# Two attentions of a decoder: the heads' outputs packed into 256 rows before the output projection

## What was changed

The 16 output rows of each head are moved from `oT` into `oc`, 256 rows in two tiles of 128, by eight transfers a batch: even groups go to the lower 64 partitions, odd groups to the upper. The reciprocals are spread over these rows alone, in eight transfers in place of four, and GpSimd multiplies two tiles of 512 columns in place of four. The projection contracts two tiles, with the plain transposed weights.

```diff
-        self.terms = terms or (lambda par, k: [(self.oT[:, par, h, k * P:(k + 1) * P], self.woP[:, h, :])
-                                               for h in range(HG)])
+        self.terms = terms or (lambda par, k: [(self.oc[:, c, k * P:(k + 1) * P], self.wo[:, c, :])
+                                               for c in range(KC)])
...
-            self.woP = mem.sb("woP", [P, HG, D])
+            self.wo = mem.sb("wo", [P, KC, D])
+            self.oc = mem.sb("oc", [P, KC, S])
...
-            self.spread = mem.sb("spread", [P, HG * S])
+            self.spread = mem.sb("spread", [P, KC, S])
...
+        for a in range(2):
+            for j in range(HPG):
+                at = a * (P // 2) + j * DK
+                pool.dma_start(self.oc[at:at + DK, :, :],
+                               self.oT[j * VT:j * VT + DK, par, :, :].rearrange("p (c a) t -> p a c t", a=2)[:, a, :, :])\
+                    .then_inc(self.oc_moved, 16)
         pool.wait_ge(self.inv_ready, b + 1)
...
-        for j in range(HPG):
-            pool.dma_start(self.spread[j * VT:(j + 1) * VT, :], self.inv_dram[j:j + 1, :].to_broadcast([VT, HG * S]))\
-                .then_inc(self.inv_spread, 16)
-        pool.wait_ge(self.inv_spread, b * (16 * HPG) + 16 * HPG)
-        o = self.oT[:, par, :, :].rearrange("p h t -> p (h t)")
-        pool.tensor_tensor(o, o, self.spread[:, :], ALU.mult).then_inc(self.o_scaled, 1)
+        for a in range(2):
+            for j in range(HPG):
+                at = a * (P // 2) + j * DK
+                row = self.inv_dram[j:j + 1, :].rearrange("j (c a t) -> j a c t", a=2, t=S)[:, a, :, :]
+                pool.dma_start(self.spread[at:at + DK, :, :], row.to_broadcast([DK, KC, S])).then_inc(self.inv_spread, 16)
+        pool.wait_ge(self.oc_moved, b * (32 * HPG) + 32 * HPG)
+        pool.wait_ge(self.inv_spread, b * (32 * HPG) + 32 * HPG)
+        pool.tensor_tensor(self.oc[:, :, :], self.oc[:, :, :], self.spread[:, :, :], ALU.mult).then_inc(self.o_scaled, 1)
...
-        w = np.zeros((H, 2 * DK, D), f)
-        w[:, :DK] = a[n + "_Wo"].T.reshape(H, DK, D)
-        o[n + "_WoP"] = w.reshape(2 * D, D)
+        o[n + "_WoT"] = np.ascontiguousarray(a[n + "_Wo"].T)
```

More of the change, by code:

```diff
@@ L268, in __init__ @@
         self.has_bo, self.factor, self.row = bo is not None, factor, row
-        self.terms = terms or (lambda par, k: [(self.oT[:, par, h, k * P:(k + 1) * P], self.woP[:, h, :])
-                                               for h in range(HG)])
+        self.terms = terms or (lambda par, k: [(self.oc[:, c, k * P:(k + 1) * P], self.wo[:, c, :])
+                                               for c in range(KC)])
         if heads:
-            self.woP = mem.sb("woP", [P, HG, D])
+            self.wo = mem.sb("wo", [P, KC, D])
+            self.oc = mem.sb("oc", [P, KC, S])
+            self.oc_moved = sem("oc_moved")
             self.oT = mem.sb("oT", [P, 2, HG, S])
@@ L320, in load @@
         if self.heads:
-            sp.dma_start(self.woP[:, :, :], self.d[self.heads + "_WoP"].rearrange("(c p) n -> p c n", p=P)).then_inc(self.c_loaded, 16)
+            sp.dma_start(self.wo[:, :, :], w_in(self.d[self.heads + "_WoT"])).then_inc(self.c_loaded, 16)
         if isinstance(self.bo_in, str):
```

## The program it belongs to

```python
# window attention; the cross attention is the same with a context of 1601 tokens,
# biases and no mask
q, k, v = heads(x @ Wq.T), heads(x @ Wk.T), heads(x @ Wv.T)
attn = softmax(where(window_mask, q @ k.T / sqrt(16) + slopes * rel, -inf))
out = (attn @ v).transpose(0, 2, 1, 3).reshape(B, S, 256)
return out @ Wo.T
...
x = layernorm(x + L0_attn(x))
x = layernorm(x + L0_xattn(x, ctx_1024))
```

## Baseline

| what | value |
|---|---|
| time, median of 3 runs | 4073.56 us (4073.13 to 4073.82) |
| profiled execution, its own time | 4081.39 us |
| its span | 4079.0 us |
| mean granted TensorE clock | 0.904 of full |
| TensorE busy | 3365.5 us, 83% |
| VectorE busy | 2331.9 us, 57% |
| ScalarE busy | 1766.4 us, 43% |
| GpSimd busy | 440.3 us, 11% |

### Profiler output for the unedited kernel

How to read it: one execution, slowest core, us unless ns; L and a number is a source line. 1 busy time by engine, 2 the same in 40 slices (tenths; PEclk the granted TensorE clock), 3 DMA queues, 4 the chain that set the end, 5 groups by cost and what they waited for, 6 DMA issues and landing times. The chain is left out here.

```text
span 4079.0 us, 55583 instructions
## 1 busy us (share of the span) xinstructions
PE 3365.5 (83%) x19386; PEld 1793.7 (44%) x19386; DVE 2331.9 (57%) x3831; ACT 1766.4 (43%) x3261; POOL 440.3 (11%) x477
## 2 busy tenths in 40 slices
PE   6989994695999999999999762999916899999453
PEld 3766662372333333333333261666613666666211
DVE  6433332454777788787877320444456566653686
ACT  4544442420676676666766610222212433442232
POOL 0011121002010100101001117000060000000001
PEclk8999996896999999999999965999957999999675
DMA  7534323755454454645454043111142111110100
GB/s 221 123 80 90 82 59 127 258 170 92 50 69 66 74 73 69 88 61 75 57 59 59 17 178 129 45 46 46 42 141 92 43 43 43 50 58 11 52 26 36
DMA packets 277740, 326.24 MB, mean 80 GB/s; under 512 B 82552, under 2 KB 231424, under 8 KB 275186
## 3 DMA queue, kind: packets, MB, share of 16 engines
q1 hardware_dynamic: 262258, 275.67, 30.6%
q0 software_dynamic: 15232, 47.20, 4.1%
HBM read 220.84 MB, written 100.66 MB: 79 GB/s over the span
## 5 line engine op out<-in xcount | busy, mean ns | idle before, releaser
L1267 DVE TENSOR_REDUCE xa_half_max<-xa_pA 128x1 f32<-128x801 f32 (+1 forms) x1024 | 973.5, 986 | 260.6 <-PE xa_pA L1156 215.9
L1245 ACT ACTIVATE xa_probs<-xa_pB 128x512 f32<-128x512 f32 (+1 forms) x1664 | 887.8, 600 | 412.0 <-PE xa_pB L1166 409.0
L1156 PE MATMUL xa_pA<-xa_kx,xa_qx 96*128 96x512 bf16 (+2 forms) x2048 | 539.6, 346 | 67.4 <-DVE xa_half_max L1267 38.1
L1166 PE MATMUL xa_pB<-xa_qx,xa_kx 99*128 99x512 bf16 (+1 forms) x1664 | 558.4, 382 | 4.8 <-ACT xa_probs L1245 4.8
L1180 PE MATMUL xa_pO<-xa_probs,xa_v 128*32 128x512 f32 (+1 forms) x3328 | 443.9, 604 | 4.4
L1156 PEld LDWEIGHTS xa_pA<-xa_kx,xa_qx 96*128 96x128 bf16 x2048 | 150.2, 98 | 583.0 <-DVE xa_half_max L1267 417.4
L1166 PEld LDWEIGHTS xa_pB<-xa_qx,xa_kx 99*128 99x128 bf16 (+1 forms) x1664 | 164.5, 100 | 229.5 <-ACT xa_probs L1245 102.4
L770 DVE TENSOR_REDUCE wa_negmax<-wa_pA 128x4 f32<-128x768 f32 x128 | 122.3, 957 | 245.9 <-PE wa_pA L608 243.1
L1600 PE MATMUL et_p<-ek_w,et_xT 128*128 x568 | 258.4, 598 | 1.3 <-ACT et_xT L1638 1.1
L2027 PE MATMUL mx_pS<-mx_cn,mx_pT 128*128 128x256 f32 (+1 forms) x832 | 194.5, 392 | 13.8 <-ACT mx_probs L2149 13.8
L2007 PE MATMUL mx_pS<-mx_cT,mx_qk 128*128 128x512 f32 (+1 forms) x512 | 183.2, 510 | 7.0 <-ACT mx_qk L2096 7.0
(11 more groups left out here) (318 smaller groups left out, 4953.6 us busy)
## 6 DMA issues: line engine op xcount, KB each, us to landing
xa_kx<-kx_parts SPq DMA_DIRECT2D x192, 200.1 KB, 7.8
kx_parts<-pc_parts SPq DMA_DIRECT2D x64, 303.0 KB, 3.1
wa_kq<-k_parts SPq DMA_DIRECT2D x192, 72.0 KB
mx_cT<-in_cT SPq DMA_DIRECT2D x8, 1601.0 KB
vx<-pc_vs SPq DMA_DIRECT2D x50, 256.0 KB
wa_qq<-q_parts SPq DMA_DIRECT2D x192, 64.0 KB
xa_qx<-qx_parts SPq DMA_DIRECT2D x192, 64.0 KB, 8.2
xa_v_raw<-vx SPq DMA_DIRECT2D x32, 384.0 KB
```

The source lines that it names most:

```text
L1156: mm = pe.matmul(pA[h][:, at - lo:at - lo + w], qx[0:SPLIT, hg, j, qt * P:(qt + 1) * P], kx[0:SPLIT, hg, j, at:at + w], start=True, stop=True)
L1166: pe.matmul(bank(what)[0:m, :], kx[0:ROWS_B, hg, j, kt * P:kt * P + m], qx[0:ROWS_B, hg, j, :], start=True, stop=True).then_inc(scored, 1)
L1245: act.activation(probs[0:m, slot_of(u, kt, j), :], bank(("second", u, kt, j))[0:m, :], ACT.Exp).then_inc(exped, 1)
L1267: dve.tensor_reduce(half_max[:, tile, h:h + 1], pA[h][:, 0:HALF[h + 1] - HALF[h]], AX.X, ALU.max, negate=True).then_inc(half_maxed, 1)
```

## Forecast, written ahead of the run

TensorE was taken to set the pace in both attentions. Savings of 25.8 + 21 + 6 + 2 us, less about 3 us for packing, gave 52 us, so 4022 us, 8 in 10 between 4008 and 4038.

## Measured

The kernel now needs 1.6% less time.

The changed kernel takes 4007.01 us (median of 4 runs, 4005.38 to 4009.03) against 4073.69 us (4073.13 to 4075.61) for the kernel before in the same comparison: ratio 0.9836, 95% interval 0.9819 to 0.9853, 66.7 us less. A second comparison gave 4006.52 against 4076.29 us, ratio 0.9830 (0.9813 to 0.9848), 69.8 us less. The prediction was 4022 us, so a gain of 52 us.

The account below looks back on a forecast made before the run.

Parts of the forecast that it names:

- The step that failed: Scaling chain on GpSimd's queue: ends level or 1 to 3 us sooner, 0 to 4 us gained, nothing in the sum.
- 3 us for packing in the tails: Exposed last batches: packing ahead of the last two stores costs about 3 us, subtracted from the gain.
- 25.8 us in the cross attention's stream: Seven streamed batches of the cross attention: 28 projection steps, each 0.92 us shorter, save 25.8 us.
- 21 us in the window attention's stream: Seven streamed batches of the window attention: 28 shorter projection steps save an estimated 80% of 25.8 us, 21 us.
- 6 and 2 us from the projection in the two exposed tails: Last batch: four half-clock window steps save about 6 us; the cross tail, followed by VectorE, about 2 us.
- The forecast's way to a slower result: Late packing and spread, chain some 10 us longer a batch, window attention waits: 80 us lost, about 4100 us; slower 0.03.
- the projection's own terms, 55 us: Halved output projection: 25.8 and 21 us in the two streams, 6 and 2 us in the exposed tails.

## Afterwards

### Why the prediction was right in its cause and too small in its size

The main cause is the one forecast: TensorE bounds both attentions, and the projection's halved contraction takes work from it. With four contraction tiles put back alone (two of them zero weights) and packing, halved spread and halved product kept, the kernel took 4062.5 us; with two tiles it takes 4006.5 us. The removed matrix multiplications are worth 56.0 us of the 67 to 70 us gained. The rest, 14.1 us (4076.7 against 4062.5 us), comes from the scaling chain on GpSimd's queue, from the gathering of the denominators to the product's end, which the change shortened as well.

The step that failed is the one on this chain. The prediction let it end level or 1 to 3 us sooner, counted 0 to 4 us gained, and then put nothing for it into the sum; it also charged 3 us for packing in the tails. In the stream of the window attention alone, its seven batches that overlap with the next batch's scores, the shorter chain is worth 12 to 14 us.

Step by step:

- *25.8 us in the cross attention's stream, from 28 steps shorter by 0.92 us.* Nearly right. A step became 0.86 us shorter (1.89 to 1.03 us). That stream went from 1136.7 to 1112.0 us, and back to 1136.0 us with four tiles. VectorE, busy for 865 of 1137 us, did not take over the pace.
- *21 us in the window attention's stream, put at 80% because TensorE is less busy there.* Too low. Between four tiles and two the stream differs by 23.8 us and TensorE's busy time by 23.3 us: one for one. Its idle time did not absorb what was removed, 31.0 us with four tiles and 30.6 with two.
- *The scaling chain ends level or 1 to 3 us sooner, worth 0 to 4 us, nothing in the sum.* The direction was right, and so was that the chain ends close to where the window attention wants it; the price was the largest miss. With four tiles but the shorter chain, the window attention's stream took 436.2 us against 447.8 and 449.6 us in two profiles of the kernel before: 11.6 to 13.4 us. With two tiles, lengthening the chain again to what it was (195.9 us in seven batches, 193.9 before, 172.0 after) by two spare products took the stream from 412.5 to 425.5 us. TensorE's waits for the product inside the stream, 6.1 and 9.8 us in the two profiles of before, fell to 0.2 us with the shorter chain; the sum left out even the 6.1 us that the prediction had read. It also left out what can follow a wait: after 1.59 and 3.17 us of idling the projection step ran 3.57 and 3.40 us, not 1.92 to 1.99, at a granted clock of 0.54 and 0.57. These two steps are 3.0 us of the 4.5 us by which TensorE's busy time in the stream fell (409.7 to 405.2) with the same 5231 records.
- *6 and 2 us from the projection in the two exposed tails, less 3 us for packing ahead of the last two stores.* Both sizes were wrong, in opposite directions. Four tiles put back lengthened the tails by 3.2 and 1.8 us, not 6 and 2. The prediction took all four steps of the window attention's tail to be at half clock; but with eight records a step only the first two were (3.75 and 3.78 us, then 1.99 twice), while with four records all four were (2.04 to 2.08 us). As for the packing, in the window attention's tail the store of the reciprocals does leave later, 5.97 us after the gathering began against 4.68 us, but the spread and the product give that back: from gathering to the product's end the chain takes 16.9 us against 18.6. In all the tails gained 6.5 and 4.0 us in the first pair of profiles, 3.0 and 3.9 us in the second; that of the window attention was 41.9 us in one profile of the kernel before and 38.6 us in the other, where one step and not three ran at half clock.

The forecast's way to a slower result, a chain 10 us longer a batch, did not occur. That the danger lay there was shown: with 3.94 us of spare products added to the chain, the window attention's stream took 425.5 us in place of 412.5, with the same matrix multiplications, while 1.97 us cost it only 1.7 us. That fits the slack of the chain in the changed kernel, 0.6 to 4.0 us by batch. Which part of the chain's shortening matters most, the product (2.2 us a batch) or the spread (waited for 3.5 us less a batch, of which 2.0 us is spent issuing four more transfers), was not separated.

So the sum failed mainly at one term, the shorter chain. The profiles show 24 and 24 us in the streams and 5 us in the tails for the projection; for the chain they show 12 us in the window attention's stream and 6 us in the tails against one profile of the kernel before, 13 and 2 us against the other. The sum of these is 70 or 69 us, and 67 to 70 were measured; the time came out 1 us under the range. That the projection's own terms, 55 us, came so near the 53 us of these stretches and the 56.0 us of the whole times is in part luck: the window attention's stream was put 3 us too low and the tails 3 us too high.

### What to carry to other kernels

Zero rows in a contraction cost here as much as real ones: four tiles, half of their rows zero, took 1.92 us a step, two packed ones 1.05. Where TensorE set the pace, moving the rows together by transfers on another queue paid the full time of the matrix multiplications saved. When a change shortens a side chain that ends where the bounding engine needs it, price the waits that it ends, and at more than their idle time, by looking at the duration of the instruction behind each. Read the slack of the chain stage by stage: in the cross attention's stream, where the product ended 6.7 to 7.4 us before TensorE took it up, the shorter chain gained under 1 us, and 3.94 us more of chain cost under 1 us.

### What the runs showed of the hardware

A short wait can cost TensorE its full clock, and not always. In one profile of the kernel before, the step behind a wait of 1.59 us took 3.57 us; in the other, the step behind a wait of 2.35 us took 1.96 us:

```profile
335.56 1.96 PE L339 MATMUL wa_misc<-wa_woP,wa_oT 128*128 128x256 f32 x8 [2.35 <-POOL wa_oT L413]
```

Behind the longest wait of the stream the step was slow in both profiles, 3.40 us after 3.17 us and 3.75 us after 3.60 us. The tail of the window attention, behind a wait of 23 us, varies too: of the four projection steps of the kernel before, three ran at half clock (1.2 of 2.4 GHz, 3.75 to 3.78 us) in one profile and one (3.70 us) in the other. That, and the waits of 6.1 or 9.8 us, fit the wider spread of the kernel before (15 us over 11 runs in one comparison, though 2.5 us over 4 runs in another) against 5 us for the changed one over its eight runs in two comparisons; that they cause it was not tested.
